# Second attention: maxima as biases of eight exponentials, sums as their accumulators

## The chip, the core and the metric

One NeuronCore of a Trainium2 chip. The time is the device time of one execution in microseconds. Engines: TensorE (PE; PEld are its weight loads), VectorE (DVE), ScalarE (ACT), GpSimd (POOL) and SyncE (SP), which issues DMAs. Each has its own queue and runs it in order; semaphores join them. PSUM has eight banks of 512 float32 columns in 128 partitions.

## The reference

128 sequences of 128 tokens, D = 256, float32. Rows of an embedding table are gathered; a first attention (16 heads of 64, causal band of 64 keys, biases) and a second one with a small tail are added to them:

```
h = table[x]
h = h + attn(layernorm(h))            # q, k, v: 256 -> 1024; band mask; out: 1024 -> 256
u = layernorm(h)
q, k, v = u @ Wq, u @ Wk, u @ Wv      # 16 heads of 16
a = softmax(q k^T / sqrt(256))        # no mask
z = l2norm(l2norm((a v) @ Wo) @ Wff)
h = h + gelu(z)
```

## The kernel before

The work is a software pipeline written out by hand. An iteration handles a group of four sequences (T = 4) and has eight steps; work of up to four groups is in flight at once (`d` is the distance in groups, -1 to 2). A table `AT` says in which step each piece of a group's work is done, and each engine walks the steps and issues its own part. With 32 groups there are 256 steps in which a piece of the second attention, `s2`, is done: piece v is half of the heads (c = v % 2, eight heads) of sequence t = v // 2.

A step has two parts. In the first, even steps do `x2T` (transpose of the second layer norm), `k` and `wo`; odd ones do `qk2` (projection for the second attention), `k`, in step 3 also two `xT`, and `wf` (the tail's two projections). In the second part, even steps do `z` (second attention times values), odd ones `v2`, then all do two `pv`, `q`, `v` and `o`. Each of these writes one of the four banks of `ring` (RG), and before it writes, TensorE waits (`before_on_bank`, in `job`) until the bank's last user is drained: ScalarE takes the high f16 part (`taken`, `x_hi`), then VectorE the remainder (`rest`, `x_lo`), which gives the bank back. In step 3 `wf` uses the bank of `qk2` of the same step; in step 4 `v` uses that of `z`.

The scores of the first attention stand in AB, those of the second in EF (two banks, `scores` in the profile, four heads each). In one step of the second attention:

- TensorE, `scores2` (L865): eight matmuls into EF, once the previous piece's exponentials have read it (`f_exp`).
- VectorE (L702): `neg_max2`, the negated maximum over queries of each key partition and head, bf16.
- TensorE, at the very end of the step, `less_max2` (L873): waits for it, and adds it to EF as a matmul of a broadcast `neg_max2` by an identity, one of 512 columns per bank.
- ScalarE, at the start of the next step, `exp2` (L517): one exponential of 128x1024 from EF to `f`. Behind it come that step's drains.
- VectorE, in that next step, `sums` (L665): the sum over queries to `sum2`; after the second half of a sequence, the reciprocal and `v2n`, the values divided by the sum, which `z` waits for.

Order of ScalarE's queue in a step: `exp2` of the previous step's piece, the drains of part one, the second layer norm's `x2`, in step 2 two `xn` (first layer norm, L524), in step 4 four Gelus between two table loads, the exponential of the first attention `e_f` (L552), the drains of part two (`z` or `v2`, `q`, `v`, `o`), and in step 2 two more `xn`. TensorE's `for_max` (L824) opens a step with the mask and the scores for the first attention's maxima. SyncE issues a DMA transpose of `qk2` to `qk2T` after VectorE's `rest` of `qk2`.

Of the kernel before, what the change touches and what calls it, by code (L numbers as in the profile page):

```python
# [19 lines left out]
def tower_kernel(nc, tok, table, wq, bq, wk, bk, wv, bv, wo, bo, wq2, wk2, wv2, wo2, wff, out):  # L20
# [8 lines left out]
    T = 4  # L29
# [39 lines left out]
    def jobs(s, live, part):  # L69
        return [(kind, d, n) for kind in (FIRST, SECOND)[part][s % 2] for d, n in at(kind, s, live)]  # L70
# [35 lines left out]
    with ctx:  # L106
        def sb(name, shape, dt):
            return ctx.enter_context(nc.sbuf_tensor(name, shape, dt))

        def sem(name):  # L110
            return ctx.enter_context(nc.semaphore(name))
# [53 lines left out]
        qk2 = sb("qk2", [P, 2 * (H * HALF + DH2)], F16)  # L165
        qk2T = sb("qk2T", [P, 2, 2, H // 2, P], F16)
        v2 = sb("v2", [P, 2, D], F32)
        neg_max2 = sb("neg_max2", [P, 2, 2, 4], BF16)
        f = sb("f", [P, 2, 2, 8, P], F32)
        sum2 = sb("sum2", [P, 2, H], F32)  # L170
        rsum2 = sb("rsum2", [P, 2, H], F32)
# [73 lines left out]
        qk2_in = [sem(f"qk2_in{b}") for b in range(2)]  # L245
        qk2_zero = sem("qk2_zero")
        s2_ps = sem("s2_ps")
        s2_less = sem("s2_less")
        m2_ok = sem("m2_ok")
        f_exp = sem("f_exp")  # L250
        f_sum = sem("f_sum")
        r2_ok = sem("r2_ok")
        v2n_ok = sem("v2n_ok")

# [12 lines left out]
        def ge(eng, s, value):  # L267
            if not isinstance(value, int) or value > 0:
                eng.wait_ge(s, value)  # L269

        def count(it, per, d, n):

            return it * per + (n - d * per)
# [179 lines left out]
        def _(act):  # L453
# [55 lines left out]
                                             accum_out=ss[:, e, n:n + 1]).then_inc(ss_ok, 1)  # L509
                    nc.scalar.activation(z2[:, n], b[:, D:2 * D], ACT.Copy).then_inc(done[kind], 1)  # L510

            def exp2(it, d, v):

                t, c = v // 2, v % 2
                act.wait_ge(s2_less, count(it, W, d, v + 1))
                ge(act, made["z"], count(it, T, d, t - 1))
                nc.scalar.activation(f[:, t % 2, c].rearrange("p (b m) n -> p b (m n)", b=2), EF[:], ACT.Exp,  # L517
                                     scale=SCALE2).then_inc(f_exp, 2)

            def normed(it, d, t):  # L520

# [5 lines left out]
            def iteration(it, live):  # L527
                for s in range(STEPS):
                    for d, v in before(s, live, "s2"):
                        exp2(it, d, v)  # L530
                    for kind, d, n in jobs(s, live, 0):
                        if kind != "wo":
                            taken(it, kind, d, n)
                    for d, t in before(s, live, "wo"):
                        act.wait_ge(ln2_sh, count(it, T, d, t + 1))
                        ge(act, made["x2T"], count(it, T, d, t - 1))
                        nc.scalar.activation(x2[:, t % 2], h2[:, (it - d) % 2, t], ACT.Identity, scale=rstd[:, 1, t:t + 1],
                                             bias=shift[:, 1, t:t + 1]).then_inc(x2_ok, 1)
                    if s == 2 and -1 in live:
                        normed(it, -1, 0)  # L540
                        normed(it, -1, 1)
                    if s == 4 and 2 in live:
                        act.wait_ge(nrm, count(it, 7, 2, 7))
                        act.wait_ge(done["wf"], count(it, T, 2, T))
                        ge(act, stored, count(it, 16, 2, 0))
                        for t in range(T):
                            ins = nc.scalar.activation(y[:, t], z2[:, t], ACT.Gelu, scale=inv[:, 2, t:t + 1])  # L547
                        ins.then_inc(gelu_ok, 1)
                    for d, w in at("sm", s, live):
                        act.wait_ge(st_ps, count(it, W, d, w + 1))  # L550
                        ge(act, e_l, count(it, W, d, w - 1))
                        nc.scalar.activation(e_f[:, w % 2].rearrange("p b c n -> p b (c n)"), AB[:], ACT.Exp,  # L552
                                             scale=SCALE1).then_inc(e_exp, 1)
                    for kind, d, n in jobs(s, live, 1):
                        if kind != "pv":
                            taken(it, kind, d, n)
                    if s == 2 and -1 in live:
                        normed(it, -1, 2)
                        normed(it, -1, 3)
# [5 lines left out]
        def _(dve):  # L565
# [95 lines left out]

            def sums(it, d, v):
                t, c = v // 2, v % 2
                dve.wait_ge(f_exp, count(it, 2 * W, d, 2 * v + 2))
                nc.vector.tensor_reduce(out=sum2[:, t % 2, c * 8:(c + 1) * 8], in_=f[:, t % 2, c], op=ALU.add,  # L665
                                        axis=AX.X).then_inc(f_sum, 1)
                if c == 0:
                    return
                dve.wait_ge(f_sum, count(it, W, d, v + 1))
                nc.vector.reciprocal(rsum2[:, t % 2], sum2[:, t % 2]).then_inc(r2_ok, 1)  # L670
                dve.wait_ge(r2_ok, count(it, T, d, t + 1))
                dve.wait_ge(done["v2"], count(it, T, d, t + 1))
                ge(dve, made["z"], count(it, T, d, t - 1))
                for e in range(2):
                    half = nc.vector.tensor_tensor(
                        v2n[:, t % 2].rearrange("p (c a b) e d -> p c a b e d", c=2, b=2)[:, :, :, e, e],
                        v2[:, t % 2].rearrange("p (c a b d) -> p c a b d", c=2, b=2, d=DH2)[:, :, :, e],
                        rsum2[:, t % 2].rearrange("p (c b a) -> p c b a", c=2, b=2)[:, :, e].unsqueeze(3).broadcast_to(
                            [P, 2, H // 4, DH2]), ALU.mult)
                half.then_inc(v2n_ok, 1)  # L680

            def iteration(it, live):
                for s in range(STEPS):
                    for d, w in at("sm", s, live):
                        dve.wait_ge(sm_ps, count(it, W, d, w + 1))
                        ge(dve, st_ps, count(it, W, d, w - 1))
                        nc.vector.tensor_reduce(out=neg_max[:, w % 2], in_=AB[:].rearrange("p b (c n) -> p b c n", c=C4),  # L687
                                                op=ALU.max, axis=AX.X, negate=True).then_inc(m_neg, 1)
                    for kind, d, n in jobs(s, live, 0):
                        if kind in ("x2T", "qk2", "k", "xT"):  # L690
                            rest(it, kind, d, n)
                    for d, v in before(s, live, "s2"):
                        sums(it, d, v)
                    for kind, d, n in jobs(s, live, 0):
                        if kind == "wo":
                            rest(it, kind, d, n)
                    if s == 1 and -1 in live:
                        first_norm(it)
                    for d, v in at("s2", s, live):
                        dve.wait_ge(s2_ps, count(it, W, d, v + 1))  # L700
                        ge(dve, s2_less, count(it, W, d, v - 1))
                        nc.vector.tensor_reduce(out=neg_max2[:, v % 2], in_=EF[:].rearrange("p b (c n) -> p b c n", c=4),  # L702
                                                op=ALU.max, axis=AX.X, negate=True).then_inc(m2_ok, 1)
                    for kind, d, n in jobs(s, live, 1):
                        if kind != "v2":
                            rest(it, kind, d, n)
# [5 lines left out]
        def _(pe):  # L712
# [143 lines left out]
            def scores2(it, d, v):  # L856

                t, c = v // 2, v % 2
                if c == 0:
                    pe.wait_ge(qk2_in[t % 2], 16 * (2 * (it - d) + t // 2 + 1))  # L860
                ge(pe, f_exp, count(it, 2 * W, d, 2 * v))
                for m in range(4):
                    for b in range(2):
                        r = slice(b * HALF, (b + 1) * HALF)
                        ins = MM(EF[:, b, m * P:(m + 1) * P], qk2T[r, t % 2, 1, 4 * c + m], qk2T[r, t % 2, 0, 4 * c + m],  # L865
                                 start=m == 0, stop=False, skip_group_check=True)
                ins.then_inc(s2_ps, 1)

            def less_max2(it, d, v):

                pe.wait_ge(m2_ok, count(it, W, d, v + 1))
                for b in range(2):
                    ins = MM(EF[:, b], ident_b[:], neg_max2[:, v % 2, b].unsqueeze(2).broadcast_to([P, 4, P]),  # L873
                             start=False, stop=True, skip_group_check=True)
                ins.then_inc(s2_less, 1)

            def iteration(it, live):
                for s in range(STEPS):
# [21 lines left out]
                        ins.then_inc(st_ps, 1)  # L900
                    for kind, d, n in jobs(s, live, 1):
                        job(it, kind, d, n)
                    for d, v in second:
                        less_max2(it, d, v)

            iterations(nc.tensor, iteration)

# [27 lines left out]
```

## Time and profile before

| | us |
|---|---|
| median of 3 runs | 3018.62 (3018.31 to 3019.78) |
| profiled execution, its own time | 3018.16 |
| its span, first to last instruction | 3016.4 |

Busy time is the time in which an engine had an instruction in work; overlapping ones count once. In the rows, `L` numbers are lines of the kernel, `out<-in` are tiles, `xN` the count; a bracket at the end of a timeline row is the idle time ahead of the instruction and the engine whose work ended it.

### The profile page before, as it was taken

The page shows a single profiled execution, that of the slowest core. Times are in us where ns is not written, and L with a number is a line of the kernel's source. Part 1 is how long each engine was busy: PE and PEld are TensorE (multiplying, and loading weights), DVE is VectorE, ACT ScalarE, POOL GpSimd, SP SyncE. Part 2 cuts the span into 40 slices and gives each one's busy share as a digit, 9 for nine tenths or more (in the row PEclk, how much of TensorE's full clock was granted, in tenths as well). Part 3 has the DMA queues.
Part 4 walks back from the last instruction along what each step waited for, and adds up shares of the span by engine and source line. Part 5 has one row for each costly group of instructions (what it writes and reads, how often), then busy time and mean ns, then how long its engine had stood idle before and what let it go on. Part 6 is the DMA issues. An engine that isn't in the chain of part 4 may idle for free. (4 is left out here: it accounts for less than half of the span.)

```text
span 3016.4 us, 90407 instructions
## 1 busy us (share of the span) xinstructions
PE 2905.2 (96%) x37582; PEld 1875.1 (62%) x37582; DVE 2336.0 (77%) x3949; ACT 1815.5 (60%) x3340; POOL 1947.9 (65%) x2137
## 2 busy tenths in 40 slices
PE   3999999999999999999999999999999999999985
PEld 1566666666666666666666666666666666666652
DVE  2678887788878788888788878778878788888774
ACT  2456666666656666656666655666655666665653
POOL 2666667666666666666666666666666676666661
PEclk8999999999999999999999999999999999999997
DMA  2012122222122222122221122221222221222211
GB/s 87 10 40 39 37 51 44 44 43 37 37 51 44 44 44 37 37 51 44 44 44 37 39 49 44 47 40 37 42 45 44 51 38 35 47 40 44 44 39 40
DMA packets 311385, 128.91 MB, mean 43 GB/s; under 512 B 283329, under 2 KB 302018, under 8 KB 310978
## 3 DMA queue, kind: packets, MB, share of 16 engines
q1 hardware_dynamic: 298690, 89.56, 15.7%
q0 software_dynamic: 12288, 33.57, 5.3%
q8 instruction: 299, 4.90, 0.7%
q14 instruction: 108, 0.88, 0.1%
HBM read 39.20 MB, written 16.78 MB: 19 GB/s over the span
## 5 line engine op out<-in xcount | busy, mean ns | idle before, releaser
L382 POOL TENSOR_TENSOR e_lo<-e_f,e_hi 128x1024 f16<-128x1024 f32 x256 | 545.4, 2130 | 21.9
L552 ACT ACTIVATE e_f<-scores 128x1024 f32<-128x1024 f32 x256 | 262.8, 1027 | 283.9 <-PE scores L837 270.0
L721 PE MATMUL ring<-xT_hi,w_hi 128*128 128x512 f16 x1024 | 389.1, 380 | 4.4 <-DVE k_lo L608 1.6
L721 PE MATMUL ring<-xT_lo,w_hi 128*128 128x512 f16 x1024 | 389.1, 380 | 0.0
L721 PE MATMUL ring<-xT_hi,w_lo 128*128 128x512 f16 x1024 | 388.9, 380 | 0.0
L483 ACT ACTIVATE q_hi<-ring,bias_qk 128x512 f16<-128x512 f32 x256 | 175.9, 687 | 352.1 <-PE ring L721 352.1
L368 POOL TENSOR_SCALAR_AFFINE_SELECT e_f<-e_f 128x1024 f32<-128x1024 f32 x256 | 281.3, 1099 | 144.4 <-ACT e_f L552 144.3
L702 DVE TENSOR_REDUCE neg_max<-scores 128x8 bf16<-128x1024 f32 x256 | 312.5, 1221 | 2.6 <-PE scores L865 1.9
L665 DVE TENSOR_REDUCE sum<-f 128x8 f32<-128x1024 f32 x256 | 309.6, 1209 | 4.8 <-ACT f L517 4.8
L687 DVE TENSOR_REDUCE neg_max<-scores 128x8 bf16<-128x1024 f32 x256 | 310.9, 1214 | 0.0
L608 DVE SCALAR_TENSOR_TENSOR q_lo<-ring,bias_qk,q_hi 128x512 f16<-128x512 f32 x256 | 191.9, 750 | 152.8 <-ACT q_hi L483 150.4
L379 POOL CAST e_hi<-e_f 128x1024 f16<-128x1024 f32 x256 | 265.3, 1036 | 50.5 <-POOL e_f L373 50.5
L721 PE MATMUL ring<-wo_hi,oT_hi 128*128 128x256 f16 x1024 | 279.1, 273 | 0.9 <-DVE oT_lo L618 0.9
L721 PE MATMUL ring<-wo_lo,oT_hi 128*128 128x256 f16 x1024 | 279.1, 273 | 0.0
L721 PE MATMUL ring<-wo_hi,oT_lo 128*128 128x256 f16 x1024 | 279.1, 273 | 0.0
L517 ACT ACTIVATE f<-scores 128x1024 f32<-128x1024 f32 x256 | 263.3, 1028 | 10.8 <-issue 5.9
L408 POOL TENSOR_TENSOR rstd<-rstd,pow_half 128x1 f32<-128x1 f32 x128 | 71.9, 562 | 294.2 <-DVE rstd L647 294.1
L483 ACT ACTIVATE k_hi<-ring,bias_qk 128x512 f16<-128x512 f32 x256 | 175.9, 687 | 141.8 <-PE ring L721 141.8
L608 DVE SCALAR_TENSOR_TENSOR k_lo<-ring,bias_qk,k_hi 128x512 f16<-128x512 f32 x256 | 192.3, 751 | 88.5 <-ACT k_hi L483 88.1
L613 DVE TENSOR_TENSOR v_lo<-ring,v_hi 128x512 f16<-128x512 f32 x256 | 177.0, 691 | 102.5 <-ACT v_hi L486 102.5
L486 ACT ACTIVATE v_hi<-ring 128x512 f16<-128x512 f32 x256 | 152.8, 597 | 155.4 <-PE ring L721 155.4
L721 PE MATMUL ring<-v_hi,e_hi 128*128 128x66 f16 x2048 | 216.3, 194 | 1.5 <-issue 1.0
(149 smaller groups left out, 8571.1 us busy)
## 6 DMA issues: line engine op xcount, KB each, us to landing
out_dram<-y SPq DMA_DIRECT2D x32, 512.0 KB, 3.8
rows<-in_L_tok_weight_dram,idx POOLq DMA_INDIRECT x128
res<-in_L_tok_weight_dram,idx POOLq DMA_INDIRECT x128
qk2T<-qk SPq DMA_TRANSPOSE x128, 4.6
q_hi<-in_L_attn_Wq_dram SPq DMA_DIRECT2D x1, 1024.0 KB
q_lo<-in_L_attn_Wk_dram SPq DMA_DIRECT2D x1, 1024.0 KB
k_hi<-in_L_attn_Wv_dram SPq DMA_DIRECT2D x1, 1024.0 KB
k_lo<-in_L_attn_Wo_dram SPq DMA_DIRECT2D x1, 1024.0 KB
```

The lines of the kernel that those rows point to most:

```text
L368: nc.gpsimd.affine_select(out=ef, in_=ef, compare_op=ALU.is_ge, fill=0.0, base=0, pattern=[[0, 2 * C4], [1, P]], channel_multiplier=-1).th ...
L379: nc.gpsimd.tensor_copy(e_hi[:, w % 2].rearrange("p b c n -> p (b c n)"), e_f[:, w % 2].rearrange("p b c n -> p (b c n)")).then_inc(e_h, 1)
L382: nc.gpsimd.tensor_tensor(e_lo[:, w % 2].rearrange("p b c n -> p (b c n)"), e_f[:, w % 2].rearrange("p b c n -> p (b c n)"), e_hi[:, w % 2 ...
L483: nc.scalar.activation(hi[:, n], b, ACT.Identity, bias=bias_qk[:, w, n:n + 1]).then_inc(high[kind], 1)
L517: nc.scalar.activation(f[:, t % 2, c].rearrange("p (b m) n -> p b (m n)", b=2), EF[:], ACT.Exp, scale=SCALE2).then_inc(f_exp, 2)
L552: nc.scalar.activation(e_f[:, w % 2].rearrange("p b c n -> p b (c n)"), AB[:], ACT.Exp, scale=SCALE1).then_inc(e_exp, 1)
L608: nc.vector.scalar_tensor_tensor(out=lo[:, n], in0=b, scalar=bias_qk[:, w, n:n + 1], in1=hi[:, n], op0=ALU.add, op1=ALU.subtract).then_inc ...
L613: nc.vector.tensor_tensor(v_lo[:, t, hs, 0:HD], b.rearrange("p (h d) -> p h d", d=HD), v_hi[:, t, hs, 0:HD], ALU.subtract).then_inc(done[k ...
L665: nc.vector.tensor_reduce(out=sum2[:, t % 2, c * 8:(c + 1) * 8], in_=f[:, t % 2, c], op=ALU.add, axis=AX.X).then_inc(f_sum, 1)
L687: nc.vector.tensor_reduce(out=neg_max[:, w % 2], in_=AB[:].rearrange("p b (c n) -> p b c n", c=C4), op=ALU.max, axis=AX.X, negate=True).th ...
L702: nc.vector.tensor_reduce(out=neg_max2[:, v % 2], in_=EF[:].rearrange("p b (c n) -> p b c n", c=4), op=ALU.max, axis=AX.X, negate=True).th ...
L721: ins = MM(dst, x, w, start=n == 0, stop=n == 3 * len(a) - 1, skip_group_check=True)
```

## The change

The maxima are no longer added on TensorE. VectorE writes them as float32 to `neg_max2` and multiplies them by the softmax scale into `bias2`, one column per head. ScalarE does eight exponentials of 128 columns instead of one of 1024, each with its head's column of `bias2` as bias, and each gives the sum over its columns to a column of `sum2` through the accumulator. Heads 0 to 3 are done in the step of the scores, behind the drain of `q` and ahead of that of `v`; heads 4 to 7 at the start of the next step, where the whole exponential was. VectorE's sum is left out, and `neg_max2` has one buffer instead of two. The semaphore `f_exp` now counts the halves.

```diff
+        neg_max2 = sb("neg_max2", [P, 8], F32)
+        bias2 = sb("bias2", [P, 8], F32)
...
-            def exp2(it, d, v):
+            def exp2(it, d, v, some):
                 t, c = v // 2, v % 2
-                act.wait_ge(s2_less, count(it, W, d, v + 1))
+                act.wait_ge(m2_ok, count(it, W, d, v + 1))
                 ge(act, made["z"], count(it, T, d, t - 1))
-                nc.scalar.activation(f[:, t % 2, c].rearrange("p (b m) n -> p b (m n)", b=2), EF[:], ACT.Exp,
-                                     scale=SCALE2).then_inc(f_exp, 2)
+                ge(act, r2_ok, count(it, T, d, t - 1))
+                for h in some:
+                    ins = nc.scalar.activation(f[:, t % 2, c, h], EF[:, h // 4, h % 4 * P:(h % 4 + 1) * P], ACT.Exp,
+                                               scale=SCALE2, bias=bias2[:, h:h + 1],
+                                               accum_out=sum2[:, t % 2, c * 8 + h:c * 8 + h + 1])
+                ins.then_inc(f_exp, 1)
...
                     for d, v in before(s, live, "s2"):
-                        exp2(it, d, v)
+                        exp2(it, d, v, range(4, 8))
...
                     for kind, d, n in jobs(s, live, 1):
+                        if kind == "v":
+                            for dd, v in at("s2", s, live):
+                                exp2(it, dd, v, range(0, 4))
                         if kind != "pv":
                             taken(it, kind, d, n)
+                    if "v" not in [kind for kind, _, _ in jobs(s, live, 1)]:
+                        for d, v in at("s2", s, live):
+                            exp2(it, d, v, range(0, 4))
...
             def sums(it, d, v):
                 t, c = v // 2, v % 2
-                dve.wait_ge(f_exp, count(it, 2 * W, d, 2 * v + 2))
-                nc.vector.tensor_reduce(out=sum2[:, t % 2, c * 8:(c + 1) * 8], in_=f[:, t % 2, c], op=ALU.add,
-                                        axis=AX.X).then_inc(f_sum, 1)
                 if c == 0:
                     return
-                dve.wait_ge(f_sum, count(it, W, d, v + 1))
+                dve.wait_ge(f_exp, count(it, 2 * W, d, 2 * v + 2))
                 nc.vector.reciprocal(rsum2[:, t % 2], sum2[:, t % 2]).then_inc(r2_ok, 1)
...
-                        ge(dve, s2_less, count(it, W, d, v - 1))
-                        nc.vector.tensor_reduce(out=neg_max2[:, v % 2], in_=EF[:].rearrange("p b (c n) -> p b c n", c=4),
-                                                op=ALU.max, axis=AX.X, negate=True).then_inc(m2_ok, 1)
+                        nc.vector.tensor_reduce(out=neg_max2[:].rearrange("p (b c) -> p b c", b=2),
+                                                in_=EF[:].rearrange("p b (c n) -> p b c n", c=4),
+                                                op=ALU.max, axis=AX.X, negate=True).then_inc(m2_raw, 1)
+                        dve.wait_ge(m2_raw, count(it, W, d, v + 1))
+                        ge(dve, f_exp, count(it, 2 * W, d, 2 * v))
+                        nc.vector.tensor_scalar(bias2[:], neg_max2[:], SCALE2, None, ALU.mult).then_inc(m2_ok, 1)
...
-                                 start=m == 0, stop=False, skip_group_check=True)
+                                 start=m == 0, stop=m == 3, skip_group_check=True)
                 ins.then_inc(s2_ps, 1)
-
-            def less_max2(it, d, v):
-
-                pe.wait_ge(m2_ok, count(it, W, d, v + 1))
-                for b in range(2):
-                    ins = MM(EF[:, b], ident_b[:], neg_max2[:, v % 2, b].unsqueeze(2).broadcast_to([P, 4, P]),
-                             start=False, stop=True, skip_group_check=True)
-                ins.then_inc(s2_less, 1)
...
-                    for d, v in second:
-                        less_max2(it, d, v)
```

## Rows read from the trace of the kernel before

**Rows 1.** The profile page, busy time of each engine, and the granted TensorE clock in 40 slices

```profile
PE 2905.2 (96%) x37582; PEld 1875.1 (62%) x37582; DVE 2336.0 (77%) x3949; ACT 1815.5 (60%) x3340; POOL 1947.9 (65%) x2137
...
PEclk8999999999999999999999999999999999999997
```

**Rows 2.** Who waited for whom, TensorE alone, from 130 to 2890 us

```profile
PE ring L785 <- DVE o_f L630: 6.4, 29, 0.6
...
PE ring L721 <- DVE qk L622: 0.6, 1, 0.6
```

**Rows 3.** Groups by line and shape: busy us, mean ns | idle us before it

```profile
L873 PE MATMUL scores<-neg_max,ident_b 128*128 128x512 bf16 x512 | 154.2, 383 | 10.7 <-DVE neg_max L702 10.7
...
L665 DVE TENSOR_REDUCE sum<-f 128x8 f32<-128x1024 f32 x256 | 309.6, 1209 | 4.8 <-ACT f L517 4.8
...
L660 DVE TENSOR_SCALAR rstd<-mv 128x4 f32<-128x4 f32 x32 | 5.5, 171 | 1.1
```

**Rows 4.** Timeline of ScalarE: start us, us, what; squares with accumulator reads

```profile
1507.74 0.38 ACT L508 ACTIVATE square<-ring 128x256 f32<-128x256 f32 x1 [0.61 <-PE ring L721]
1508.02 0.19 ACT L508 ACTIVATION_READ_ACCUMULATOR square<-ring 128x1 f32 x1
1508.11 0.38 ACT L508 ACTIVATE square<-ring 128x256 f32<-128x256 f32 x1
```

**Rows 5.** Timeline of TensorE, end of step 2 and start of step 3

```profile
1525.25 0.60 PE L873 MATMUL scores<-neg_max,ident_b 128*128 128x512 bf16 x2
1525.78 0.39 PE L824 MATMUL scores<-ident_h,band 64*128 64x256 bf16 x4
```

**Rows 6.** Timeline of VectorE in step 2, the reduction of the second scores

```profile
1521.56 1.22 DVE L702 TENSOR_REDUCE neg_max<-scores 128x8 bf16<-128x1024 f32 x1
```

**Rows 7.** Timeline of ScalarE from step 2 into step 3

```profile
1523.72 0.69 ACT L483 ACTIVATE q_hi<-ring,bias_qk 128x512 f16<-128x512 f32 x1 [1.73 <-PE ring L721]
1525.02 0.60 ACT L486 ACTIVATE v_hi<-ring 128x512 f16<-128x512 f32 x1 [0.61 <-PE ring L721]
1525.51 0.59 ACT L490 ACTIVATE oT_hi<-ring 128x512 f16<-128x512 f32 x1
1525.99 1.09 ACT L524 ACTIVATE xn<-rows,shift,rstd 128x256 f32<-128x256 f32 x2
1526.97 1.02 ACT L517 ACTIVATE f<-scores 128x1024 f32<-128x1024 f32 x1
1527.88 0.60 ACT L497 ACTIVATE qk<-ring 128x512 f16<-128x512 f32 x1
1528.35 0.61 ACT L499 ACTIVATE qk<-ring 128x512 f16<-128x512 f32 x1
```

**Rows 8.** Timelines of VectorE and TensorE in step 3, at wf

```profile
1528.99 0.69 DVE L622 TENSOR_TENSOR qk<-ring,qk 128x512 f16<-128x512 f32 x1 [0.93 <-ACT qk L499]
...
1529.81 0.38 PE L721 MATMUL ring<-wf_hi,zT_hi 128*128 128x512 f16 x1
```

**Rows 9.** Timeline of ScalarE from step 3 into step 4

```profile
1535.37 0.69 ACT L483 ACTIVATE q_hi<-ring,bias_qk 128x512 f16<-128x512 f32 x1 [1.28 <-PE ring L721]
...
1537.63 1.03 ACT L517 ACTIVATE f<-scores 128x1024 f32<-128x1024 f32 x1
1538.54 0.41 ACT L476 ACTIVATE x2T_hi<-ring 128x256 f16<-128x256 f32 x1
1539.75 0.69 ACT L483 ACTIVATE k_hi<-ring,bias_qk 128x512 f16<-128x512 f32 x1 [0.80 <-PE ring L721]
...
1545.68 0.38 ACT L479 ACTIVATE zT_hi<-ring 128x256 f16<-128x256 f32 x1
```

**Rows 10.** Timelines of VectorE and TensorE in step 4, at v

```profile
1546.09 0.42 DVE L604 TENSOR_TENSOR zT_lo<-ring,zT_hi 128x256 f16<-128x256 f32 x1 [0.48 <-ACT zT_hi L479]
...
1546.59 0.38 PE L721 MATMUL ring<-w_hi,xT_hi 128*128 128x512 f16 x1
```

**Rows 11.** Timeline of ScalarE in an even step without tables or layer norms

```profile
1565.84 1.02 ACT L552 ACTIVATE e_f<-scores 128x1024 f32<-128x1024 f32 x1 [3.21 <-PE scores L837]
```

More of the change, by code:

```diff
@@ L167, in tower_kernel @@
         v2 = sb("v2", [P, 2, D], F32)
-        neg_max2 = sb("neg_max2", [P, 2, 2, 4], BF16)
+        neg_max2 = sb("neg_max2", [P, 8], F32)
+        bias2 = sb("bias2", [P, 8], F32)
         f = sb("f", [P, 2, 2, 8, P], F32)
@@ L247, in tower_kernel @@
         s2_ps = sem("s2_ps")
-        s2_less = sem("s2_less")
+        m2_raw = sem("m2_raw")
         m2_ok = sem("m2_ok")
         f_exp = sem("f_exp")
-        f_sum = sem("f_sum")
         r2_ok = sem("r2_ok")
```

## The prediction

> **What bounds the kernel.** I read the page first: TensorE is busy for 2905.2 of 3016.4 us, the next engine, VectorE, for 2336.0, ScalarE for 1815.5, and the granted clock is full from the second slice to the last but one [rows 1]. Then TensorE's waits: between 130 and 2890 us it waits for VectorE's `o_f` 29 times, 6.4 us in all, and for little else [rows 2]. So from end to end the time is the length of TensorE's own queue. An instruction taken from that queue is won in full, and work added to another engine is free until TensorE meets a wait for it. The reader has therefore to ask two things: what leaves TensorE's queue, and where the later ScalarE first makes TensorE wait. The second is read from the timelines [rows 7 to 11].
>
> **What leaves TensorE.** `less_max2` is two matmuls of 512 columns in each of 256 steps, x512 [rows 3]. The pair takes 0.60 us where one takes 0.38, so they follow each other at 0.22 us and the group's two slots are 0.43 us [rows 5]. From its start to that of the next matmul are 0.53 us. The 0.10 us more stands ahead of `for_max` and I leave it there, since that instruction changes the rows of the array in use and stays. 256 x 0.432 = 110.6 us off; with the 0.10 it would be 136, which I keep as the other end. The new `stop=m == 3` costs nothing.
>
> **VectorE.** It loses the sum over queries, 309.6 us [rows 3], and gains a product of 128x8 per step, nearest to the 171 ns of the 128x4 one [rows 3], with a wait of about 0.1 us for its own reduction: 256 x 0.27 = 69 us. It ends 240 us lighter, and earlier ahead of `o_f`, so I count the 6.4 us of rows 2 as won (bounds 0 and 6.4). The maxima come in time: the reduction that started at 1521.56 took 1.22 us [rows 6], and with the product and the wait `bias2` stands at 1523.05, or 1.2 us sooner as the sum ahead of it is gone. The first half of the exponentials is not reached before 1524.31 (below).
>
> **ScalarE.** One exponential of 1024 columns takes up 0.91 us of its queue (1526.97 to 1527.88) [rows 7]. Eight of 128 columns with accumulators take its place. No row has one, so I build it from the square with its accumulator read: from one start to the next 0.37 us at 256 columns [rows 4]. A column costs (1.02 - 0.60)/512 = 0.82 ns [rows 7], so 128 fewer are 0.105 us off. The bias column costs what separates `q_hi` from `v_hi` at the same size, 0.69 - 0.60 = 0.09 us [rows 7]. One is 0.355 us, and a half of four 1.42 us. Bounds: a half no longer than the whole exponential now, 0.91 us, and one in which nothing overlaps, 4 x (0.38 - 0.105 + 0.09 + 0.19) = 2.24 us [rows 4, 7]. I take 1.42, since rows 4 show the very sequence. ScalarE's busy time grows by about 256 x 1.9 = 490 us to some 2,300, still under TensorE's. That is no bound, but the halves stand in the queue ahead of drains: heads 0 to 3 after `q_hi` and ahead of `v_hi`, heads 4 to 7 where the whole one was.
>
> By the Trainium skill ("ScalarE: Activation LUTs", section "What ACT_TABLE_LOAD costs") an ACTIVATE is 186 ns + 0.833 ns a column, 93 ns more for a pointer operand, with 93 ns of overlap between neighbours; eight small ones thus pay the fixed part eight times, which speaks against the change. The rows here agree within some 20 ns on the 0.60 us of `v_hi` and the 0.09 us of the bias. By it alone, with reads of the accumulator free, a half would be an estimated 1.17 us and the time below 2939 us; by the rows with the read it is 1.42.
>
> **Where TensorE meets it: wf of step 3.** Steps 2 and 3 of an iteration hold the most: four `xn` of the first layer norm in step 2, of which two ahead of the exponential. Start at `q_hi`, 1523.72, whose input TensorE gives at the same time as now. An operation starts about 0.10 us before the one ahead of it ends. So: first half from 1524.31 to 1525.73; `v_hi` to 1526.22; `oT_hi` to 1526.70; two `xn`, 0.98, to 1527.68; second half to 1529.10; first `qk` 0.47 to 1529.57; the second ends 0.61 later at 1530.18. Now it ends at 1528.96 [rows 7]. VectorE's `qk` rest follows within 0.03 and takes 0.69, so it ends at 1530.90 instead of 1529.68 [rows 8]. In step 3 `wf` uses the ring bank of `qk2`, and so waits for exactly this. It started at 1529.81, 0.13 us behind the release and without idle time; TensorE now gets there 0.43 us sooner, at 1529.38. With 0.05 us for the hand-over it waits until 1530.95: 1.57 us of stall.
>
> **And v of step 4.** From `q_hi` at 1535.37 likewise: first half 1535.96 to 1537.38, `v_hi` and `oT_hi` to 1538.34, second half to 1539.76, `x2T_hi` 0.31 to 1540.07. Today `k_hi` starts at 1539.75 after 0.80 us of idle time [rows 9], so it is 0.32 us late. Behind it stand two table loads, four Gelus, the exponential of the first attention and `zT_hi`, back to back, all 0.32 late. `zT_lo` waits for `zT_hi` (0.48 us of idle time ahead) and ends at 1546.51 now, 1546.83 then; `v` uses the bank of `z` and starts at 1546.59 now [rows 10], 1546.16 if TensorE could. Stall: 1546.88 - 1546.16 = 0.72 us.
>
> The other steps keep their cover: in odd ones the waits of ScalarE before `qk`, `k` and `wf` take the delay up; in even ones it stands still for 3.21 us ahead of `e_f` [rows 11]. `v_lo` and `oT_lo` come 0.5 to 0.7 us later but are asked for over 1 us after that. The transpose of `qk2` that SyncE issues moves with the `qk` rest, and its reader is a step, some 11 us, away. In the fill and the drain, where chains decide, the sum leaves one chain and 1.9 us of exponentials enter it: bounds -10 and +10, taken as nothing.
>
> **Sum.** The stalls need both the first norm of a coming group and the `wf` of a past one, which 29 iterations have: 29 x (1.57 + 0.72) = 66 us. Span 3016.4 - 110.6 - 6.4 + 66 = 2965.4. The profiled execution took 3018.16 us, 1.8 over its span, and the median is 3018.62: so 2.2 over the span, and the forecast is 2968 us, ratio 0.983.
>
> **Rivals.** With h for a half, the stalls are 29 x (2.29 + 4 (h - 1.42)), since two halves stand ahead of each of the two places.
> *Reads that don't overlap (slower).* If the accumulator must be read out before the next exponential starts, h is 2.24: 29 x 5.57 = 162 us, and 3018.6 - 117 + 162 = 3063 us. It decides from h = 1.85, or 0.46 us an exponential. Against it: rows 4. For it: they are of two squares whose accumulators are never followed by a third, and none has a bias column.
> *Cover for all (faster).* If a half costs 0.91 us or the bank is released sooner than I think, the stalls shrink to 7 us or none: 2902 to 2909 us, and 2880 if the 0.10 us ahead of `for_max` goes too. For it: the idle time of ScalarE over the whole, 40% [rows 1]. Against it: steps 3 and 4 are above the mean.
> *Break-even.* h near 1.85, or stalls also at ordinary steps (`k`'s bank, `wo` behind `oT_lo` in step 6), about 2 us more an iteration: 58 us, 3026 us.
>
> **Chances.** Forecast (2940 to 2998) 0.60; cover for all, below 2940, 0.17; break-even, 2998 to 3040, 0.14; reads in series, above 3040, 0.09. Some third of the break-even case lies below the old time. Taking 0.2% (6 us) as what a measurement of this kernel tells from no change: faster 0.81, same 0.03, slower 0.16. Range for 8 in 10: 2915 to 3025 us; the likeliest case's own is 2940 to 2998.
>
> **What would show it.** In the changed profile: L873's group gone and no other matmul changed; a start-to-start time of the small exponentials near 0.355 us (rival one: 0.56); TensorE waiting for `qk` once an iteration for 1.6 us, about 45 us in all, and for `zT_lo` for 0.7 us, about 20; the waits for `o_f` gone; TensorE busy for some 2795 us. I am wrong if the waits for `qk` are absent, if TensorE waits in ordinary steps too, or if the step without either stall is not 0.43 us shorter.

## The result, and the profile after

The changed kernel takes 3011.34 us (median of 14 runs, 3010.47 to 3013.08), the one before 3019.57 us in the same comparison: ratio 0.9973, interval 0.9966 to 0.9981. It is faster by 8 us, where 50 us were forecast. The sign and the range held; the size did not.

The page of the changed kernel, its busy time, the granted clock, and the two groups of the new exponentials (busy us, mean ns | idle time ahead):

```profile
PE 2820.3 (94%) x37070; PEld 1829.6 (61%) x37070; DVE 2165.3 (72%) x3949; ACT 2236.6 (74%) x7180; POOL 1953.0 (65%) x2137
...
PEclk8999999999999999999999999999999999999997
...
L519 ACT ACTIVATE f<-scores,bias 128x128 f32<-128x128 f32 x2048 | 731.6, 391 | 3.3 <-DVE bias L713 3.2
...
L519 ACT ACTIVATION_READ_ACCUMULATOR f<-scores,bias 128x1 f32 x2048 | 474.9, 232 | 0.0
```

TensorE is busy for 85 us less than in [rows 1], where 110 were expected, and the span is only 6.3 us shorter. Of the some 25 us between the two, 23 are gone once the stalls are (2797.0 us in the last kernel below). ScalarE went from 1815.5 to 2236.6 us. The exponential with its read is charged 391 + 232 ns, but these overlap; the timeline below shows what they take up. Who waited for whom, TensorE alone, 130 to 2890 us (total, times, longest):

```profile
PE ring L731 <- DVE zT_lo L614: 26.2, 58, 0.5
PE ring L731 <- DVE qk L632: 24.5, 30, 1.3
PE ring L731 <- DVE v_lo L623: 23.1, 31, 0.7
PE ring L795 <- DVE o_f L640: 2.6, 1, 2.6
```

The wait for `o_f` of [rows 2] is down to a single one, near the end of the run. Three new ones stand there, together 73.8 us. Two were forecast, the third, `v_lo`, was not, and `zT_lo` comes 58 times, twice an iteration. This view counts the matmul engine's idle time; some of a stall is charged to the weight load ahead of it. The full length is better read from the distance between fixed marks: the start of each step's mask matmul in `for_max`. The table has it for one iteration near 1550 us, for every kernel of this study; the last column is the device time. Without `less_max2` and without a stall a step takes 10.34 us (odd), 10.98 (even) and 11.21 (step 3, which has the transposes); in the kernel before it takes 0.43 us more:

| kernel | 0 | 1 | 2 | 3 | 4 | 5 | 6 | 7 | sum, us | median, us |
|---|---|---|---|---|---|---|---|---|---|---|
| before | 11.42 | 11.17 | 11.51 | 11.65 | 11.42 | 10.77 | 11.42 | 10.77 | 90.13 | 3019.6 |
| after | 11.90 | 10.34 | 11.58 | 12.19 | 11.66 | 10.34 | 11.29 | 10.34 | 89.64 | 3011.3 |
| e1_no_less | 11.22 | 10.73 | 11.37 | 11.59 | 10.98 | 10.33 | 10.99 | 10.34 | 87.55 | 2937.9 |
| e2_late | 11.22 | 10.89 | 11.88 | 15.04 | 12.38 | 10.33 | 11.49 | 10.34 | 93.57 | 3089.4 |
| e3_xn_early | 11.91 | 10.34 | 11.58 | 11.21 | 11.67 | 10.33 | 11.29 | 10.33 | 88.66 | 2983.3 |
| e4_bias9 | 11.91 | 10.34 | 11.58 | 12.18 | 11.67 | 10.33 | 11.28 | 10.34 | 89.63 | 3009.1 |
| e5_no_acc | 11.53 | 10.34 | 11.19 | 11.82 | 10.99 | 10.34 | 10.99 | 10.34 | 87.54 | 2939.9 |
| e6_early | 11.22 | 10.34 | 11.19 | 12.21 | 10.99 | 10.34 | 10.98 | 10.34 | 87.61 | 2949.9 |
| e7_early_xn | 11.22 | 10.34 | 11.20 | 11.22 | 10.98 | 10.34 | 10.99 | 10.34 | 86.63 | 2920.7 |
| e8_early_xn_fold | 11.21 | 10.34 | 10.99 | 11.21 | 10.99 | 10.33 | 10.99 | 10.34 | 86.40 | 2910.2 |
| e9_late_xn | 11.22 | 10.89 | 11.88 | 12.49 | 12.37 | 10.34 | 11.49 | 10.34 | 91.02 | 3054.5 |
| e10_fold | 11.90 | 10.33 | 11.06 | 12.81 | 11.66 | 10.34 | 11.27 | 10.34 | 89.71 | 3011.2 |

Over the 30 full iterations the medians are within 0.02 us of these rows, but for step 3 of e2_late, whose median is 13.47 us.

Steps 5 and 7 show the gain undisturbed: 10.77 to 10.34, 0.43 us. Steps 0, 2, 3, 4 and 6 give it back: 0.92 + 0.60 + 0.98 + 0.68 + 0.31 = 3.5 us of stalls an iteration, against 8 x 0.43 = 3.4 us won. What is left of the gain, 0.5 us an iteration, are stalls that the kernel before had itself: 0.40 us for `o_f` in step 1 (11.17 against 10.77) and 0.10 in step 2.

ScalarE from step 2 into step 3, after (the answer to [rows 7]):

```profile
1515.71 0.69 ACT L483 ACTIVATE q_hi<-ring,bias_qk 128x512 f16<-128x512 f32 x1 [1.73 <-PE ring L731]
1516.29 0.36 ACT L519 ACTIVATE f<-scores,bias 128x128 f32<-128x128 f32 x1
1516.54 0.20 ACT L519 ACTIVATION_READ_ACCUMULATOR f<-scores,bias 128x1 f32 x1
1516.64 0.37 ACT L519 ACTIVATE f<-scores,bias 128x128 f32<-128x128 f32 x1
...
1517.66 0.62 ACT L486 ACTIVATE v_hi<-ring 128x512 f16<-128x512 f32 x1
1518.14 0.63 ACT L490 ACTIVATE oT_hi<-ring 128x512 f16<-128x512 f32 x1
1518.62 1.12 ACT L528 ACTIVATE xn<-rows,shift,rstd 128x256 f32<-128x256 f32 x2
1519.61 0.39 ACT L519 ACTIVATE f<-scores,bias 128x128 f32<-128x128 f32 x1
...
1520.97 0.65 ACT L497 ACTIVATE qk<-ring 128x512 f16<-128x512 f32 x1
1521.45 0.66 ACT L499 ACTIVATE qk<-ring 128x512 f16<-128x512 f32 x1
```

From one small exponential to the next are 0.35 us, and a half takes up 1.37 us (1516.29 to 1517.66), not more than was expected. From `q_hi` to the start of the second `qk` are 5.74 us, 4.63 before. TensorE in step 3:

```profile
1521.06 1.04 PE L770 MATMUL ring<-ident,xn 128*128 128x128 f32 x8
1522.89 0.39 PE L731 MATMUL ring<-wf_hi,zT_hi 128*128 128x512 f16 x1 [0.80 <-DVE qk L632]
```

The transposes end near 1521.9, and `wf` starts at 1522.89, once the remainder of `qk2` is taken. Next, step 2 on GpSimd and VectorE:

```profile
1514.57 1.10 POOL L368 TENSOR_SCALAR_AFFINE_SELECT e_f<-e_f 128x1024 f32<-128x1024 f32 x1
...
1513.54 1.22 DVE L708 TENSOR_REDUCE neg_max<-scores 128x8 f32<-128x1024 f32 x1
1514.79 0.91 DVE L713 TENSOR_SCALAR bias<-neg_max 128x8 f32<-128x8 f32 x1
1515.61 0.41 DVE L614 TENSOR_TENSOR zT_lo<-ring,zT_hi 128x256 f16<-128x256 f32 x1
```

The reduction takes what it took in [rows 6]. The product of 128x8 behind it was thought to take 0.17 us and takes 0.91; it ends within 0.03 us of the end of GpSimd's affine select, which had started first. Of the 256 products 95 take over 0.3 us, nearly all in steps 0, 2 and 6, and each of them ends within 0.06 us of a GpSimd instruction that had started ahead of it, 92 times this select. Behind it stands `zT_lo`, which step 2's `v` needs. Last, the place that the prediction missed, VectorE and TensorE in step 0:

```profile
1574.70 0.69 DVE L623 TENSOR_TENSOR v_lo<-ring,v_hi 128x512 f16<-128x512 f32 x1 [1.13 <-ACT v_hi L486]
...
1574.27 0.44 PE L803 MATMUL ring<-ident,x 128*128 128x128 f32 x2
1575.45 0.39 PE L731 MATMUL ring<-xT_hi,w_hi 128*128 128x512 f16 x1 [0.75 <-DVE v_lo L623]
```

In step 0 `k` uses the bank of the `v` of step 7. It comes directly behind `x2T`, 0.27 us of work, and so is the earliest job of any step to ask for the bank of the previous `v`. `v_lo` ends at 1575.39, and `k` starts at 1575.45. The same place in the kernel before:

```profile
1491.53 0.69 DVE L613 TENSOR_TENSOR v_lo<-ring,v_hi 128x512 f16<-128x512 f32 x1 [0.45 <-ACT v_hi L486]
...
1492.49 0.38 PE L721 MATMUL ring<-xT_hi,w_hi 128*128 128x512 f16 x1
```

`v_lo` ended at 1492.22, only 0.27 us ahead of `k`. So this release had little cover before the change, and the trace of the kernel before shows it.

### The profile page after: what moved, and what is told of

Read it like the earlier page. It is cut to its first block and busy times, and to the rows that moved or that the text cites. A ratio compares the mean times of both kernels' runs of the same rounds, so it can differ in the third digit from the quotient of the medians.

```text
span 3010.1 us, 93472 instructions
## 1 busy us (share of the span) xinstructions
PE 2820.3 (94%) x37070; PEld 1829.6 (61%) x37070; DVE 2165.3 (72%) x3949; ACT 2236.6 (74%) x7180; POOL 1953.0 (65%) x2137
## 5 line engine op out<-in xcount | busy, mean ns | idle before, releaser
L519 ACT ACTIVATE f<-scores,bias 128x128 f32<-128x128 f32 x2048 | 731.6, 391 | 3.3 <-DVE bias L713 3.2
L519 ACT ACTIVATION_READ_ACCUMULATOR f<-scores,bias 128x1 f32 x2048 | 474.9, 232 | 0.0
L708 DVE TENSOR_REDUCE neg_max<-scores 128x8 f32<-128x1024 f32 x256 | 312.0, 1219 | 80.8 <-PE scores L875 80.7
L694 DVE TENSOR_REDUCE neg_max<-scores 128x8 bf16<-128x1024 f32 x256 | 311.0, 1215 | 0.0
L731 PE MATMUL ring<-w_hi,xT_hi 128*128 128x512 f16 x512 | 194.7, 380 | 26.2 <-DVE zT_lo L614 26.2
L731 PE MATMUL ring<-v_lo,e_hi 128*128 128x66 f16 x2048 | 215.5, 192 | 0.0
L731 PE MATMUL ring<-v_hi,e_lo 128*128 128x66 f16 x2048 | 214.1, 192 | 0.0
```

The lines of the kernel that those rows point to most:

```text
L519: ins = nc.scalar.activation(f[:, t % 2, c, h], EF[:, h // 4, h % 4 * P:(h % 4 + 1) * P], ACT.Exp, scale=SCALE2, bias=bias2[:, h:h + 1], a ...
L708: nc.vector.tensor_reduce(out=neg_max2[:].rearrange("p (b c) -> p b c", b=2), in_=EF[:].rearrange("p b (c n) -> p b c n", c=4), op=ALU.max ...
L731: ins = MM(dst, x, w, start=n == 0, stop=n == 3 * len(a) - 1, skip_group_check=True)
```

## The experiments

Each was timed in 3 rounds beside the kernel before. The base is the changed kernel unless said otherwise.

**e1_no_less: the kernel before, TensorE's part of the change alone.** The maxima are awaited but not subtracted.

```diff
-                act.wait_ge(s2_less, count(it, W, d, v + 1))
+                act.wait_ge(m2_ok, count(it, W, d, v + 1))
...
-                    for d, v in second:
-                        less_max2(it, d, v)
```

> The kernel before without less_max2: the whole exponential waits for VectorE's maxima but doesn't subtract them (that part of the computation is left out), VectorE's sum stays. Theory A (TensorE's queue gives 0.43 us a step, and what is lost afterwards is lost to stalls behind the small exponentials): 256 x 0.432 = 110.6 us off, small stalls appear because TensorE asks sooner (wf of step 3 about 0.35 us, k of step 0 about 0.2 us), 29 x 0.55 = 16 us; time about 2920 us. Rival B (another wait takes the place of the removed matmuls whatever ScalarE does): the time stays above 2980 us, with TensorE idle in every step.

2937.87 us, ratio 0.973 (0.9714 to 0.9747). Theory A's mechanism, 10.34 us in the ordinary odd step, but 18 us above its sum, since stalls remain that it did not name. Waits of TensorE, 130 to 2890 us:

```profile
PE ring L783 <- DVE o_f L629: 13.6, 34, 2.0
PE ring L804 <- DVE v2n L674: 10.8, 31, 1.3
PE ring L719 <- DVE qk L621: 9.3, 31, 2.7
```

The stall at `wf` (0.38 us in step 3) and at `k` (0.24 in step 0) are those expected; at `z` of step 2 it waits some 0.4 us for `v2n`, which still stands behind VectorE's sum, and in step 1 0.39 us for `o_f`, as before. So the matmuls were worth 82 us as they stood, and what replaced them on ScalarE and VectorE, the sum that VectorE loses counted in, cost 73 us of it.

**e2_late: all eight exponentials at the start of the next step.**

```diff
-                        if kind == "v":
-                            for dd, v in at("s2", s, live):
-                                exp2(it, dd, v, range(0, 4))
...
                     for d, v in before(s, live, "s2"):
+                        exp2(it, d, v, range(0, 4))
                         exp2(it, d, v, range(4, 8))
```

> The changed kernel, with all eight exponentials at the start of the next step (none between q_hi and v_hi). Theory A (v_lo and oT_lo late, each at one place: k of step 0 waits 0.90 us for v's bank, wo of step 6 0.30 us for oT_lo): these two stalls go, step 3 and 4 keep theirs since as much work stands ahead of qk and x2T_hi: 30 x 1.2 = 36 us less, 2975 us. Rival B (the stalls come from the sum of ScalarE's work ahead of the part-one drains, wherever it stands): no change from 3011 us, since the stall at k of step 0 would only move to another bank.

3089.40 us, ratio 1.0233 (1.0216 to 1.025): slower than both kernels, and both theories missed. The first part of A was right: `k` of step 0 (0.24 us left) and `wo` of step 6 no longer wait for `v_lo` and `oT_lo`. What it overlooked shows in ScalarE's timeline, with the `wf` that waits for it:

```profile
1550.63 0.69 ACT L483 ACTIVATE q_hi<-ring,bias_qk 128x512 f16<-128x512 f32 x1 [1.74 <-PE ring L726]
1552.50 0.60 ACT L486 ACTIVATE v_hi<-ring 128x512 f16<-128x512 f32 x1 [1.18 <-PE ring L726]
...
1559.10 0.61 PE L726 MATMUL ring<-wf_hi,zT_hi 128*128 128x512 f16 x1 [2.08 <-DVE qk L627]
```

ScalarE idles for 1.18 us ahead of `v_hi`: the 0.61 us of [rows 7], and the stall at `v` of step 2. In the changed kernel the first half fills this time; here it is unused, and all eight stand ahead of `qk`, `x2T_hi` and `k_hi`. VectorE's queue, which follows `k_hi`, is later too, and with it `zT_lo`. The stall at `wf` rises from 0.95 to 2.2 us, at `v` of step 4 from 0.67 to 1.4, at `v` of step 6 from nothing to 0.5; `o_f` in step 1 costs 0.5 us again, and `v2n` in step 2 some 0.25. And in the 2.2 us of this iteration the clock falls; the granted clock is the number behind the bracketed count:

```profile
1558.00:1559.00 1.00, 0.00 (x0) 1.00 0.03 8
1559.00:1560.00 1.00, 0.90 (x3) 0.52 0.00 0
1560.00:1561.00 1.00, 1.00 (x4) 0.50 0.61 122
1561.00:1562.00 1.00, 1.00 (x12) 0.50 1.14 214
1562.00:1563.00 1.00, 1.00 (x37) 0.77 1.00 188
```

From 1559 us on TensorE runs at half its clock, 1.2 instead of 2.4 GHz, for some 3.4 us. `wf` takes 2.67 us and not 1.39. Between 200 and 2890 us this happens at only two places of this run, both in step 3, though all 29 iterations have nearly the same idle time there (29 waits, 60.3 us in all, the longest 2.1). So it is 3 us of the 78 us and not 46, as one would think who sees this iteration alone, and what picks these two stays open.

**e9_late_xn: e2_late with the four xn ahead of e_f.**

> All eight exponentials at the start of the next step (as e2_late, 3089 us), and all four xn ahead of e_f in step 2. In e2_late TensorE idles 2.2 us ahead of wf of step 3, and then wf and the next matmuls run at a granted clock of 0.5 for some 3.5 us; in the changed kernel it idles 0.95 us there and the clock stays at 1. Theory A (the longer idle time is what drops the clock): 0.98 us of xn leave, the idle time is 1.2 to 1.3 us, the clock stays at 1, and 0.98 + 1.6 = 2.6 us an iteration are won: 30 x 2.6 = 78 us, 3011 us. Rival B (the clock falls for another reason, for instance the xT transposes next to the late exponentials): only 0.98 us an iteration go, 3060 us, with the clock still at 0.5 behind wf.

3054.47 us, ratio 1.0119 (1.0102 to 1.0136); 35 us less than e2_late. The stall at `wf` is 1.27 us, and no stretch of this run between 200 and 2890 us is below full clock. That fits theory A's mechanism, but 27 of the 29 longer idle times left the clock alone too, so two falls are weak evidence. My sum was wrong, since it charged the fall to every iteration: 29 x 0.98 = 28 us for the `xn`, and 3 for the two falls, are close to the 35 measured.

**e3_xn_early: four xn ahead of e_f in step 2.**

```diff
                         normed(it, -1, 0)
                         normed(it, -1, 1)
+                        normed(it, -1, 2)
+                        normed(it, -1, 3)
...
-                    if s == 2 and -1 in live:
-                        normed(it, -1, 2)
-                        normed(it, -1, 3)
```

> The changed kernel, with all four xn of a group ahead of e_f in step 2 (two of them stood behind oT_hi). Theory A (wf of step 3 waits for qk because 1.8 us of exponentials and 1.0 us of xn stand ahead of it): 0.98 us leave, the 0.95 us of stall at wf go, 2983 us, and the wait of e_f in step 2 covers the xn. Rival B (the stall is DMA's or VectorE's): no change, or a new stall at z of step 2 since e_f is later: 3005 to 3015 us.

2983.28 us, ratio 0.9878 (0.9862 to 0.9894), as theory A had it, and only step 3 moved: 12.19 to 11.21 us. What stood ahead of `qk` was the cause of this stall.

**e4_bias9: the product over nine columns.**

```diff
-        neg_max2 = sb("neg_max2", [P, 8], F32)
-        bias2 = sb("bias2", [P, 8], F32)
+        neg_max2 = sb("neg_max2", [P, 9], F32)
+        bias2 = sb("bias2", [P, 9], F32)
```

> The changed kernel, where neg_max2 and bias2 have a ninth, unused column, so that VectorE's product is over 9 columns and not 8. In the changed profile this product takes 0.17 us in odd steps and 0.9 to 1.1 us in most even ones, and there it ends together with a GpSimd instruction. Theory A (the 8-column form needs the port that GpSimd holds, an odd count doesn't): it takes 0.17 to 0.2 us everywhere and the stall of 0.56 us at v of step 2 goes; but wf of step 3 waits for the same release of qk, so its stall grows by as much: within 3 us of 3011. Rival B (that stall is a loss of its own): 16 us less, 2995 us. Rival C (the width has nothing to do with it): the product still takes up to 1.1 us.

3009.06 us, ratio 0.997 (0.9958 to 0.9981). It settles nothing on stalls, since the product is as it was: 463 ns in the mean, and in step 2

```profile
1514.78 1.10 POOL L369 TENSOR_SCALAR_AFFINE_SELECT e_f<-e_f 128x1024 f32<-128x1024 f32 x1
...
1515.00 0.91 DVE L715 TENSOR_SCALAR bias<-neg_max 128x9 f32<-128x9 f32 x1
```

it starts at 1515.00 while GpSimd's instruction runs, and ends with it again. So rival C: the odd width does nothing for it. By the Trainium skill ("SBUF — State Buffer", section "Who interferes with whom") VectorE's tensor_scalar in a two-port mode and a GpSimd instruction exclude each other, and the second to start waits for the whole of the first; the rows fit that, in both kernels.

**e10_fold: no product at all.** The scores leave the ring scaled by 2^-8 for q and for k, so the reduction writes `bias2`.

```diff
-                         scale=SCALE2, bias=bias2[:, h:h + 1]
+                         scale=1.0, bias=bias2[:, h:h + 1]
...
-                        nc.vector.tensor_scalar(bias2[:], neg_max2[:], SCALE2, None, ALU.mult).then_inc(m2_ok, 1)
```

> The changed kernel with VectorE's product gone (scores scaled as they leave the ring, the reduction writes bias2, the qk rest is two instructions), exponentials and xn where the change put them. Theory A (stalls at two places behind the same release don't add: what v of step 2 no longer waits, wf of step 3 waits instead): v of step 2 falls from 0.56 us to 0, wf of step 3 rises from 0.95 to about 1.6 us, the rest stays: 3008 to 3016 us. Rival B (each stall is a loss of its own): 2995 us or less.

3011.19 us, ratio 0.9972 (0.9961 to 0.9983): no gain, as theory A had it. Step 2 went from 11.58 to 11.06 us, step 3 from 12.19 to 12.81. The product did hold up `v` of step 2 for 0.5 us, and it cost nothing, because what TensorE does not lose there it waits at `wf` of step 3 for `qk`, whose time ScalarE's queue sets. The remainder of `qk` is two instructions here, which may be why step 3 grew by 0.1 us more than step 2 fell.

**e5_no_acc: the eight exponentials without their accumulators.** The sums are left out, `sum2` is a constant.

```diff
-                                               scale=SCALE2, bias=bias2[:, h:h + 1],
-                                               accum_out=sum2[:, t % 2, c * 8 + h:c * 8 + h + 1])
+                                               scale=SCALE2, bias=bias2[:, h:h + 1])
```

> The changed kernel without accum_out: the eight small exponentials stay, their sums are not taken (sum2 is a constant, that part of the computation is left out). It measures how the price of a half turns into stalls. Theory A (a half 1.0 us and not 1.37, stalls fall by the difference times the halves that stand ahead of them): wf of step 3 0.95 to 0.2 us, v of step 4 0.67 to 0, wo of step 6 0.30 to 0, k of step 0 0.90 to 0.5, v of step 2 stays at 0.56: 30 x 2.1 = 62 us less, 2950 us. Rival B (the reads overlap with the exponentials and cost nothing, the stalls come from elsewhere): 3005 to 3011 us.

2939.94 us, ratio 0.9736 (0.972 to 0.9752). Four exponentials now take 1.00 us, from 1500.98 to the next operation at 1501.98, and not 1.37:

```profile
1500.98 1.19 ACT L520 ACTIVATE f<-scores,bias 128x128 f32<-128x128 f32 x4
```

So a read of the accumulator takes up 0.09 us, with 2048 of them some 190 us of ScalarE, and it costs 71 us of the run: each place falls by 0.37 us for each half ahead of it, down to nothing (step 0 by 0.37, step 4 by 0.67, step 6 by 0.30; steps 2 and 3 by 0.76 together). Theory A had 2950 us, 10 more: it left the stall in step 2 as it was, and that fell from 0.60 to 0.21 us.

**e6_early: heads 0 to 3 ahead of q_hi.**

```diff
-                        if kind == "v":
+                        if kind == "q":
                             for dd, v in at("s2", s, live):
                                 exp2(it, dd, v, range(0, 4))
```

> The changed kernel, with heads 0 to 3 ahead of q_hi and not behind it. Theory A (what matters is which idle time of ScalarE the exponentials stand in; ahead of q_hi are 1.3 to 1.7 us of it): v_lo and oT_lo are on time, so k of step 0 waits 0.2 us, wo of step 6 not at all, v of step 4 not at all; in step 2 bias2 comes only when q_hi could start, so nothing is won for wf of step 3: 30 x 1.6 = 49 us less, 2962 us. Rival B (maxima are not ready, ScalarE blocks ahead of q_hi and the bank of q comes late): above 3011 us. Rival C (as in the run with all eight at the start of the next step, less idle time used behind q_hi makes it slower): above 3030 us.

2949.88 us, ratio 0.9769 (0.9753 to 0.9786). Steps 0 and 4 are as expected; step 3 kept its stall, but step 2 lost most of its own, so it is 12 us better than expected. The same work costs 61 us less, one place further up in ScalarE's queue.

**e7_early_xn: e6_early with e3_xn_early's edit.**

> Heads 0 to 3 ahead of q_hi, and all four xn ahead of e_f in step 2. Theory A (the two gains are at different places and add): 2962 less the 28 us of the earlier xn, 2934 us; left are v of step 2 with 0.56 us and k of step 0 with 0.2 us. Rival B (both draw on the same idle time of step 2, ahead of e_f and q_hi): 2950 to 2960 us.

2920.66 us, ratio 0.9673 (0.9657 to 0.9689): the 29 us of the `xn` add to e6_early, as in theory A. The time is 13 us below A's, since e6_early already was 12 better than expected.

**e8_early_xn_fold: and e10_fold's edit.**

> As the one before, and VectorE's product is gone: qk2 and its remainder are scaled by 2^-8 each as they leave the ring, so the scores come out scaled, the reduction writes bias2 itself and the exponentials have scale 1; VectorE's qk rest is two instructions of 256 columns. Theory A (the product waits up to 0.9 us for a GpSimd instruction in even steps, and through zT_lo it delays v of step 2 by 0.56 us and m2_ok): that stall goes, 30 x 0.56 = 17 us less, 2917 us. Rival B (zT_lo then meets the same GpSimd instruction, or the later qk rest costs as much at wf of step 3): 2930 to 2940 us.

2910.16 us, ratio 0.9637 (0.9621 to 0.9653): 3.4% faster than the changed kernel, 3.6% than the one before. With the stall of step 3 gone, the product's removal does pay, 10.5 us and not A's 17, as e6_early had left only 0.21 us of the stall in step 2. These are some 7 us; about 3 more are won behind the last full iteration. Its page:

```profile
span 2908.4 us, 93344 instructions
...
PE 2797.0 (96%) x37070; PEld 1833.9 (63%) x37070; DVE 2103.0 (72%) x3821; ACT 2256.9 (78%) x7180; POOL 1951.2 (67%) x2137
```

Of the eight steps only step 0 is off its length, by 0.23 us. ScalarE has the same eight exponentials as in the changed kernel.

## Why the prediction was wrong in size

- **What TensorE gives back: right.** 0.43 us a step (10.77 to 10.34 in steps 5 and 7), without the 0.10 us ahead of `for_max`, which is still there. The wait for `o_f` went too, and it was worth more than the 6.4 us of [rows 2], which leave out the part charged to the weight load: 0.40 us an iteration, some 12 us.
- **The price of a half on ScalarE: right.** 1.42 us expected, 1.37 measured: 0.25 us for the exponential with its bias (e5_no_acc) and 0.09 for the read. No run takes the bias away by itself. The rival with reads in series falls.
- **wf of step 3 and v of step 4: right.** 1.57 us expected; measured were 0.95 in step 3 plus the 0.56 that TensorE had already waited in step 2, 1.51 in all. The stall in step 2 was not foreseen; without the product, in e10_fold, all but 0.08 us of it moves to step 3, which then has 1.60. 0.72 expected in step 4, 0.67 measured. e3_xn_early shows that the first has the cause named.
- **"The other steps keep their cover": wrong, and the step that failed.** I wrote that `v_lo` and `oT_lo` come 0.5 to 0.7 us later and are asked for over 1 us after that. That does not hold for the bank of `v` in step 0: there `k` asks for it, and in the kernel before `v_lo` ended 0.27 us ahead of `k`. `v_lo` now comes 0.65 us later (`q_hi` to `v_hi` 1.95 us and not 1.30) and TensorE 0.43 sooner, and `k` stalls 0.90 us; `wo` of step 6 waits 0.30 us for `oT_lo`. These 1.2 us in 30 iterations are 36 us. e6_early, which puts `v_lo` and `oT_lo` back in time, takes both away but for 0.24 us, and that remains in e1_no_less too, where TensorE is just as early and ScalarE's queue as before. The break-even rival named just these two places, with a chance of 0.14, and the result lies in its range.
- **VectorE's product: mis-sized.** 0.17 us expected from a row of a similar one, 0.47 measured in the mean, with the wait for GpSimd in most even steps. e10_fold shows that this cost nothing here; in e8_early_xn_fold its absence is worth 10.5 us. VectorE became 171 us lighter and not 240.
- **Fill and drain as nothing: too low.** From the end of the 30th full iteration (2844.0 us before, 2828.8 after) to the end of the span are 172.4 us before and 181.3 after, 9 us more, and the fill is 0.6 us longer. The sum had counted the matmuls of the 16 pieces outside the full iterations as 7 us won. So fill and drain are 16 us of the miss. In the drain, granted clock before and then after (the number behind the count):

```profile
2879.00:2889.00 10.00, 9.39 (x112) 1.00 0.28 54
...
2879.00:2889.00 10.00, 7.39 (x104) 0.72 0.01 2
2889.00:2899.00 10.00, 8.16 (x112) 0.84 0.55 107
2899.00:2909.00 10.00, 7.76 (x138) 0.84 0.01 2
2909.00:2919.00 10.00, 7.54 (x101) 0.92 0.42 105
```

In the changed kernel it falls while TensorE waits 2.6 us for `o_f`; the same wait is 1.9 us before, where the clock stays at 1.00 to 2960 us. No run tests how much of the 16 us the clock is.

The account of the span, forecast 51 us shorter and measured 6: over the full iterations 44 us were forecast and 16 measured. The stalls there are some 103 us instead of 66, of which `k` and `wo` are 36, less some 8 us by which the stalls of the kernel before were underrated. Fill and drain add the other 16.

## What to carry to other kernels

Where one engine's queue is the bound and the others only follow, work moved off it costs what the late releases behind it cost, and this is decided by its place in the follower's queue: the same eight exponentials gave 3089, 3011 and 2950 us by place alone and, with the `xn` moved and VectorE's product gone, 2910. Before such a move, list for every job of the bounding engine, in every step and not in a typical one, which release it waits for and how many microseconds of its queue stand ahead of it; the shortest is where it will stall. And two stalls of which the later one waits for a release that the earlier one doesn't move don't add: clear the later one first, or the earlier one's removal shows nothing.

## What the runs showed of the hardware

- A read of the accumulator of 128 partitions takes up 0.09 us of ScalarE's queue (1.37 and 1.00 us for four exponentials with and without), though its row says 0.23 us.
- VectorE's product of 128x8 took 0.17 us alone and up to 1.10 us beside a GpSimd instruction that had started first, nearly always its affine select: 95 of 256 in the changed kernel, each ending within 0.06 us of it. Nine columns didn't change that (e4_bias9).
- TensorE fell to a granted clock of 0.5 for 3.4 us in two iterations of e2_late, while it was idle for 2.2 us. The same idle time in the other 27 left it at 1.00, as did one of 1.6 us in e10_fold.
